# One of eight key tiles of each attention step is transposed by TensorE instead of by DMA

**Trace summary.** How to read it: one execution, slowest core, us unless ns; L and a number is a source line. 1 busy time by engine, 2 the same in 40 slices (tenths; PEclk the granted TensorE clock), 3 DMA queues, 4 the chain that set the end, 5 groups by cost and what they waited for, 6 DMA issues and landing times. The chain is left out here.

```text
span 2206.2 us, 37696 instructions
## 1 busy us (share of the span) xinstructions
PE 1905.9 (86%) x11684; PEld 1310.1 (59%) x11685; DVE 1596.5 (72%) x2737; ACT 1371.5 (62%) x1827; POOL 1091.5 (49%) x675
## 2 busy tenths in 40 slices
PE   5999998899888779899888898988879988983797
PEld 4777775566555555556554565555545555662676
DVE  5434433988787777888876787877778888886664
ACT  3333333877777667778776777776667777783111
POOL 1000004766565555666655565655555666643454
PEclk9999998999999999999999999999999999996899
DMA  4445447999999999999999999999999999997343
GB/s 156 139 158 165 135 146 196 195 196 196 189 192 198 204 207 193 185 196 201 184 195 207 196 194 186 188 199 173 207 208 185 194 194 187 196 209 202 101 143 101
DMA packets 1221425, 402.43 MB, mean 182 GB/s; under 512 B 1110142, under 2 KB 1200766, under 8 KB 1221248
## 3 DMA queue, kind: packets, MB, share of 16 engines
q1 hardware_dynamic: 1214848, 381.21, 88.9%
q0 software_dynamic: 6400, 18.92, 2.7%
HBM read 72.84 MB, written 60.85 MB: 61 GB/s over the span
## 5 line engine op out<-in xcount | busy, mean ns | idle before, releaser
L709 POOL TENSOR_TENSOR a_pos<-bias_by_column,bias_by_row 128x1024 f32<-128x1024 f32 x512 | 972.9, 1901 | 954.5 <-DVE a_tops L836 620.2
L852 DVE SCALAR_TENSOR_TENSOR a_r<-a_pair,a_r 128x1024 f16<-128x1024 f32 x512 | 623.5, 1218 | 195.0 <-ACT a_r L809 155.3
L800 ACT ACTIVATE a_pair<-a_rows,a_neg_top,scales 128x1024 f32<-128x1024 f32 x512 | 617.7, 1206 | 199.7 <-DVE a_tops L836 199.4
L836 DVE CUSTOM_DVE_ANT_0 a_rows<-a_pair,a_pos 128x1024 f32<-128x1024 f32 x512 | 623.0, 1217 | 107.6 <-PE a_pair L69 78.7
L67 PE MATMUL a_o<-a_p,a_v 128*128 128x256 f16 x2048 | 572.7, 280 | 130.8 <-DMA a_p<-a_r 130.8
L809 ACT ACTIVATE a_r<-a_pair 128x1024 f16<-128x1024 f32 x512 | 523.9, 1023 | 209.3 <-DMA a_p<-a_r 189.8
L68 PE MATMUL a_o<-a_p,a_v 128*128 128x256 f16 x2048 | 572.9, 280 | 0.0
L69 PE MATMUL a_o<-a_p,a_v 128*128 128x256 f16 x2048 | 572.6, 280 | 0.0
L67 PE MATMUL a_pair<-k,q 128*128 128x512 f16 x1024 | 402.8, 393 | 83.8 <-DVE a_r L852 37.8
L68 PE MATMUL a_pair<-k,q 128*128 128x512 f16 x1024 | 401.1, 392 | 0.0
L69 PE MATMUL a_pair<-k,q 128*128 128x512 f16 x1024 | 399.6, 390 | 0.0
(11 more groups left out here) (144 smaller groups left out, 1707.5 us busy)
## 6 DMA issues: line engine op xcount, KB each, us to landing
rel_products<-p_rel SPq DMA_DIRECT2D x32, 512.0 KB, 3.1
p_x<-x_t SPq DMA_DIRECT2D x8, 1024.0 KB, 6.2
q_halves<-p_out SPq DMA_DIRECT2D x32, 256.0 KB, 2.6
k_halves<-p_out SPq DMA_DIRECT2D x32, 256.0 KB, 2.6
v_halves<-p_out SPq DMA_DIRECT2D x32, 256.0 KB, 2.3
q<-q_halves SPq DMA_DIRECT2D x32, 256.0 KB, 3.7
k<-k_halves SPq DMA_DIRECT2D x16, 512.0 KB, 4.8
a_v<-v_halves SPq DMA_DIRECT2D x16, 512.0 KB, 5.0
```

Of the source, the lines that this page charges most:

```text
L709: pool.tensor_tensor(pos[c][:, :].rearrange("p (x y) -> p x y", y=SIDE), lw[own][:, k, :].unsqueeze(1).to_broadcast([P, CH // SIDE, SIDE]) ...
L800: act.activation(weights_of(like, s)[:, :], rows[s][:, :], ACT.Exp, bias=neg_top[:, t:t + 1], scale=scales[:, TRUE_LOGITS:TRUE_LOGITS + 1] ...
L836: dve.tensor_tensor_reduce(rows[s][:, :], score_of(like, s)[:, :], pos[c][:, :], 1.0, -3.0e38, ALU.add, ALU.max, tops[:, t, c:c + 1]) \
L852: dve.scalar_tensor_tensor(out=r_both[c][:, 1, :], in0=weights_of(like, s)[:, :], scalar=2.0 ** P_UP, in1=r_both[c][:, 0, :], op0=ALU.mult ...
```

**Timings so far.**

| | before |
|---|---|
| time, median of 3 | 2201.91 us |
| profiled execution: its own time, its span | 2208.1 us, 2206.2 us |
| mean granted TensorE clock, share of full speed | 0.951 |
| busy share of the span: TensorE, DVE, ScalarE, GpSimd | 86%, 72%, 62%, 49% |
| DMA, 800 to 1200 us: moved in all | 77.65 MB |
| of that, 8 each of stores `h` and loads `a_x_own` and `q`, 256 KB each | 6.3 MB |
| 4 loads of `k` and 2 of `a_v`, 512 KB each; 32 of bias, 64 KB each | 5.2 MB |
| the rest, 126 transposes | 66.1 MB |

**Reference program.**

```python
# 4 heads of 128 channels, 4096 tokens
qkv = jnp.einsum('oc,bchw->bohw', w_qkv, _ln_c(x))
q, k, v = map(to_heads, jnp.split(qkv, 3, axis=1))      # (1, 4, 4096, 128)
sim = jnp.einsum('bhid,bhjd->bhij', q * SCALE, k)
sim = sim + rel_pos_bias(q * SCALE, rel_height, rel_width)
attn = jax.nn.softmax(sim, axis=-1)
out = jnp.einsum('bhij,bhjd->bhid', attn, v)
x = x + out.transpose(0, 1, 3, 2).reshape(x.shape)
...
# then each token's row times the W[k] of its bin, added to the token
```

**Patch.** The last of a step's eight key tiles no longer goes through the DMA transpose, which now takes 14 tiles instead of 16. TensorE transposes its two halves, for two steps at once (four transposes), 8 steps behind the scores, into a spare half of the PSUM tensor that also takes the output's transposes; DVE copies the four results to SBUF in one instruction. `a_r` is laid out anew so that the 14 tiles lie together. The transpose of the output and its addition come one step earlier (step 5 instead of 6), since they share the PSUM tensor.

```diff
-    COPY_STEP, TURN_STEP, ADD_STEP, SEE_STEP, SUM_STEP = 5, 6, 6, 7, 6
+    COPY_STEP, TURN_STEP, ADD_STEP, SEE_STEP, SUM_STEP = 5, 5, 5, 7, 6
+    BY_DMA = JPC - 1
+    TAIL_LAG = 8
...
+        r_both = [sb(f"a_r{i}", [P, JPC, 2, P], F16) for i in range(CPT)]
+        p_both = [[sb(f"a_p{i}{c}", [P, BY_DMA, 2, QB], F16) for c in range(CPT)] for i in range(2)]
+        p_tail = [sb(f"a_p_tail{i}", [P, CPT, 2, QB], F16) for i in range(2)]
...
+        tail_ps = turn_ps[:, QB:].bitcast(F16)
...
+                    sp.dma_start_transpose(p_both[n % 2][c][:, :, :, own].rearrange("p j s q -> p (j s) q"),
+                                           r_both[c][:, 0:BY_DMA, :, :].rearrange("p j s k -> p (j s k)")) \
                       .then_inc(turned[c], 16)
...
                         pe.wait_ge(turned[c], 16 * TPQ * (n + 1))
+                        pe.wait_ge(tail_copied, n * PAIRS_PER_BLOCK + CPT // 2 + c // 2 + 1)
...
+                def turn_tails(n, like, s):
+
+                    pe.wait_ge(lo_done, n * STEPS + s + 2)
+                    if like >= 1 or s >= 2:
+                        pe.wait_ge(tail_copied, n * PAIRS_PER_BLOCK + s // 2)
+                    if s == TURN_STEP + 1 and like >= 1:
+                        pe.wait_ge(o_done, n)
+                    c = s % CPT
+                    for i in range(2):
+                        for half in range(2):
+                            k = 2 * i + half
+                            mm = pe.transpose(tail_ps[:, k * P:(k + 1) * P], r_both[c + i][:, BY_DMA, half, :],
+                                              ident_half[:, :])
+                    mm.then_inc(tail_turned, 1)
...
                         if like < NBLK:
                             score(n, like, lap, s)
+                        early = behind(n, like, s, TAIL_LAG)
+                        if early and s % 2 == 0:
+                            turn_tails(*early)
                         if s == TURN_STEP and like >= 2:
                             turn_out(n - 2, like - 2)
...
                     if t or like:
                         act.wait_ge(turned[c], 16 * (n * TPQ + t))
+                        act.wait_ge(tail_turned, n * PAIRS_PER_BLOCK + (s - CPT) // 2 + 1)
...
+                def copy_tails(n, like, s):
+
+                    t, c = divmod(s, CPT)
+                    own = slice(t * P, (t + 1) * P)
+                    dve.wait_ge(tail_turned, n * PAIRS_PER_BLOCK + s // 2 + 1)
+                    if t == 0 and like >= 2:
+                        dve.wait_ge(weighed, (n - 2) * STEPS + 2 * (c + 2))
+                    dve.tensor_copy(p_tail[like % 2][:, c:c + 2, :, own].rearrange("p c s q -> p (c s) q"),
+                                     tail_ps[:, :].rearrange("p (x q) -> p x q", q=P)).then_inc(tail_copied, 1)
...
                         late = behind(n, like, s, LOW_LAG)
                         if late:
                             low(*late)
+                        tails = behind(n, like, s, TAIL_LAG)
+                        if tails and s % 2 == 0:
+                            copy_tails(*tails)
                         if like < NBLK:
                             bias(n, like, s)
```

More of the change, by code:

```diff
@@ L540, in attend @@
     TILES_PER_STEP = JT // STEPS
-    COPY_STEP, TURN_STEP, ADD_STEP, SEE_STEP, SUM_STEP = 5, 6, 6, 7, 6
+    COPY_STEP, TURN_STEP, ADD_STEP, SEE_STEP, SUM_STEP = 5, 5, 5, 7, 6
+    BY_DMA = JPC - 1
+    TAIL_LAG = 8
+    PAIRS_PER_BLOCK = STEPS // 2
     FIRST_LAG, FIRST_STEP = 3, 3
@@ L550, in attend @@
         pos = {c: sb(f"a_pos{c}", [P, CH]) for c in range(CPT)}
-        r_both = [sb(f"a_r{i}", [P, 2, CH], F16) for i in range(CPT)]
-        p_both = [[sb(f"a_p{i}{c}", [P, 2 * JPC, QB], F16) for c in range(CPT)] for i in range(2)]
+        r_both = [sb(f"a_r{i}", [P, JPC, 2, P], F16) for i in range(CPT)]
+        p_both = [[sb(f"a_p{i}{c}", [P, BY_DMA, 2, QB], F16) for c in range(CPT)] for i in range(2)]
+        p_tail = [sb(f"a_p_tail{i}", [P, CPT, 2, QB], F16) for i in range(2)]
+        ident_half = sb("a_ident_half", [P, P], F16)
         tops = sb("a_tops", [P, TPQ, CPT])
@@ L578, in attend @@
         turned = [sem(f"a_turned{c}") for c in range(CPT)]
+        ident_ready = sem("a_ident_ready")
+        tail_turned = sem("a_tail_turned")
+        tail_copied = sem("a_tail_copied")
         weighed = sem("a_weighed")
@@ L653, in turn @@
                     sp.wait_ge(lo_done, n * STEPS + s + 1)
-                    sp.dma_start_transpose(p_both[n % 2][c][:, :, own], r_both[c][:, :, :].rearrange("p s k -> p (s k)")) \
+                    sp.dma_start_transpose(p_both[n % 2][c][:, :, :, own].rearrange("p j s q -> p (j s) q"),
+                                           r_both[c][:, 0:BY_DMA, :, :].rearrange("p j s k -> p (j s k)")) \
                       .then_inc(turned[c], 16)
@@ L761, in weigh @@
                         pe.wait_ge(turned[c], 16 * TPQ * (n + 1))
+                        pe.wait_ge(tail_copied, n * PAIRS_PER_BLOCK + CPT // 2 + c // 2 + 1)
                     for i in range(TILES_PER_STEP):
                         j = s * TILES_PER_STEP + i
-                        mm = split_product(pe, o_ps[:, 0:QB], v_half(j, 0), v_half(j, 1),
-                                           p_both[like % 2][c][:, j % JPC, :], p_both[like % 2][c][:, JPC + j % JPC, :],
-                                           j == 0, j == JT - 1)
-                    mm.then_inc(weighed, 1)
+                        if j % JPC < BY_DMA:
+                            p_hi, p_lo = [p_both[like % 2][c][:, j % JPC, i, :] for i in range(2)]
+                        else:
+                            p_hi, p_lo = [p_tail[like % 2][:, c, i, :] for i in range(2)]
+                        mm = split_product(pe, o_ps[:, 0:QB], v_half(j, 0), v_half(j, 1), p_hi, p_lo, j == 0, j == JT - 1)
+                    mm.then_inc(weighed, 1)
+                def turn_tails(n, like, s):
[11 more added lines that the diff above has]
+                    mm.then_inc(tail_turned, 1)
                 def turn_out(n, like):
                     pe.wait_ge(o_copied, n + 1)
+                    if like < NBLK - 1:
+                        pe.wait_ge(tail_copied, (n + 1) * PAIRS_PER_BLOCK + TURN_STEP // 2 + 1)
+                    else:
+                        pe.wait_ge(tail_copied, (n + 1) * PAIRS_PER_BLOCK)
                     if like >= 1:
@@ L786, in one @@
                             weigh(*late)
+                pe.wait_ge(ident_ready, 1)
                 all_blocks(pe, one)
@@ L791, in _ @@
             def _(act):
+                act.activation(ident_half[:, :], ident[:, :], ACT.Copy).then_inc(ident_ready, 1)
                 def exponent(n, like, s):
@@ L808, in high @@
                         act.wait_ge(turned[c], 16 * (n * TPQ + t))
-                    act.activation(r_both[c][:, 0, :], weights_of(like, s)[:, :], ACT.Copy, scale=2.0 ** P_UP).then_inc(hi_done, 1)
+                        act.wait_ge(tail_turned, n * PAIRS_PER_BLOCK + (s - CPT) // 2 + 1)
+                    act.activation(r_both[c][:, :, 0, :], weights_of(like, s)[:, :].rearrange("p (j k) -> p j k", k=P),
+                                   ACT.Copy, scale=2.0 ** P_UP).then_inc(hi_done, 1)
                 def copy_out(n, like):
@@ L851, in low @@
                     dve.wait_ge(hi_done, n * STEPS + s + 1)
-                    dve.scalar_tensor_tensor(out=r_both[c][:, 1, :], in0=weights_of(like, s)[:, :], scalar=2.0 ** P_UP, in1=r_both[c][:, 0, :],
+                    dve.scalar_tensor_tensor(out=r_both[c][:, :, 1, :],
+                                             in0=weights_of(like, s)[:, :].rearrange("p (j k) -> p j k", k=P),
+                                             scalar=2.0 ** P_UP, in1=r_both[c][:, :, 0, :],
                                              op0=ALU.mult, op1=ALU.subtract).then_inc(lo_done, 1)
+                def copy_tails(n, like, s):
[6 more added lines that the diff above has]
+                                     tail_ps[:, :].rearrange("p (x q) -> p x q", q=P)).then_inc(tail_copied, 1)
                 def denominators(n, like):
```

**Effect.** The edit saved 3.9% of the run time.

The change takes 2115.59 us (median, 2105.81 to 2118.22) against 2200.82 us before (2196.97 to 2203.8): a ratio of 0.9606, 95% interval 0.9571 to 0.964. That is 85 us less; 61 us were forecast.

The account below looks back on a forecast made before the run. DMA transposes were taken to bound the attention at 3.17 us a step; afterwards TensorE and DVE at 2.9 to 3.0, with gaps 3.05. Saving 0.12 us over 512 steps, 61 us, gave 2141 us, range 2085 to 2215.

Parts of the forecast that it names:

- That the DMA sets the pace before the change: In the attention, DMA transposes bound a step of about 3.17 us, with TensorE close behind.
- That the DMA's limit falls with the bytes, by 10.6% to about 2.83 us a step: In the attention, an eighth fewer DMA transposes cut the DMA's limit for a step by 10.6%, if time goes with bytes.
- That TensorE would then need 3.0 us a step: In the attention, two added transposes a step at about 0.10 us each bring TensorE from 2.80 to 3.0 us.
- That the copy takes DVE 0.7 us, so that DVE needs 2.91 us a step: In the attention, a 512-element copy every two steps adds 0.35 us a step to DVE's 2.56.
- That the limit passes from the DMA to TensorE and DVE: After the change, TensorE and DVE bound the attention step, both at 2.9 to 3.0 us.
- That the new handovers leave gaps of 0.05 us a step: Handovers from score to transposes, copy and bias, and the output's earlier transpose, leave gaps, so a step takes 3.05 us.
- The way to a slower kernel: DVE, waiting for TensorE's transposes, bounds the attention loop: a step grows 0.1 us, about 2255 us; slower by over 0.3%: 0.16.
- the 3.05: The forecast attention step in us after the change, gaps included, saving 0.12 us in each of 512 steps.

**Why the direction and range were right and the gain was undersized.**

The kernel was forecast at 2141 us (2085 to 2215) and took 2115.59 us, against 2200.82 us before. The main cause of the gain is that the DMA engines, which set the pace of the attention, have an eighth fewer transposes to make: with all 16 tiles given back to the DMA and all the rest of the change kept, the kernel took 2211.0 us, and with 14 tiles by DMA and nothing done for the last, 2064.28 us. The granted clock rose with the gain, from 0.96 to 0.98 of full speed between 500 and 1800 us, and with all 16 tiles given back it was 0.96; no run held the clock apart, so how much of the 85 us comes by way of it is not shown.

- **That the DMA sets the pace before the change: right.** It was read from a DMA share of 1.09 and from ScalarE's and TensorE's waits for transposes, 43.5 and 29.0 us in 400. The waits fell to 5.3 and 8.9. In three kernels with 16 tiles by DMA, whose TensorE and DVE work differs, it moved 194, 194 and 196 GB/s. The layout of the halves and the earlier output step, run alone, took 2199.94 us, so they are not the cause.
- **That the DMA's limit falls with the bytes, by 10.6% to about 2.83 us a step: near.** With nothing in place of the tile left out, the step fell from 3.144 to 2.864 us, by 8.9%, at 192 GB/s. The DMA relief by itself is thus worth about 139 us (2203.23 to 2064.28), of which the change keeps 85. What takes the rest back is TensorE's path: its transposes, DVE's copies and the handovers between them.
- **That TensorE would then need 3.0 us a step: wrong, and it is the step that undersized the gain.** The sum took TensorE's busy time as if it were all needed (2.80 us) and added two transposes at 0.10 us each. Both terms were too large. The start times and durations in the timeline after the change show it, in a stretch where TensorE runs two steps without a stop at a granted clock of 1.00 (1000 to 1020 us):

```profile
1002.75 0.38 PE L67 MATMUL a_pair<-k,q 128*128 128x512 f16 x1
...
1004.04 0.39 PE L793 MATMUL a_turn<-a_ident_half,a_r 128*128 128x128 f16 x4
1004.26 0.27 PE L67 MATMUL a_o<-a_p,a_v 128*128 128x256 f16 x1
1004.37 0.27 PE L68 MATMUL a_o<-a_p,a_v 128*128 128x256 f16 x1
...
1005.58 0.38 PE L67 MATMUL a_pair<-k,q 128*128 128x512 f16 x1
...
1008.18 0.38 PE L67 MATMUL a_pair<-k,q 128*128 128x512 f16 x1
```

  Four transposes hold TensorE for 1004.26 - 1004.04 = 0.22 us, 0.055 each or 0.11 a step, and a product shown as 0.27 us lets the next one begin after 0.11. The step with the transposes takes 1005.58 - 1002.75 = 2.83 us, the next one, without them, 2.60: a mean of 2.72 us, an estimated 2.77 at the mean clock of 0.98, where the sum had 3.0. The kernels bear it out: the change came to 2.973 us a step, and with two more tiles left out of the DMA's work but TensorE's the same, the step was (1843.4 - 367.4)/511 = 2.889 us, well under 3.0. The Trainium skill, "Trainium Kernel Development and Optimization", section "Performance Expectations", says that matmul busy time is a bad measure of how close a kernel is to roofline, the limit of the hardware, because matmuls are pipelined. These starts agree.
- **That the copy takes DVE 0.7 us, so that DVE needs 2.91 us a step: wrong in size.** It took 0.416 us, so by the same sum DVE needs 2.77. The estimate came from 32-bit operations. A copy of 16 elements took 160 ns, so an element of the 512 costs (416 - 160)/496 = 0.52 ns, against (1217 - 344)/896 = 0.97 ns for the 32-bit operations it was estimated from. The Trainium skill, "VectorE: DVE Perf Modes", section "Why PSUM operands drop a tier", has an operand in PSUM at up to double rate and 32-bit data from there at single rate; the two slopes agree. With the copy cut to 160 ns the kernel took 2113.3 us, so its length isn't what costs.
- **That the limit passes from the DMA to TensorE and DVE: half right.** The DMA's rate did fall, to 185 GB/s between 500 and 1800 us. But with two more tiles taken from the DMA the kernel took 2072.69 us, 43 us less than the change. After the change the DMA still costs time, beside the chain between the engines. ScalarE's waits between 500 and 1800 us show the shift, first with 14 tiles and nothing done for the last, then after the change:

```profile
ACT a_pair L831 <- DVE a_tops L868: 126.7, 184, 6.8
ACT a_r L840 <- DMA a_p<-a_r: 92.3, 91, 3.4
```

```profile
ACT a_pair L838 <- DVE a_tops L876: 186.1, 207, 8.8
...
ACT a_r L848 <- DMA a_p<-a_r: 20.4, 20, 3.4
```

  With TensorE's path ScalarE waits less for transposes and more for DVE's bias addition.
- **That the new handovers leave gaps of 0.05 us a step: too small.** The path costs 2.973 - 2.864 = 0.11 us a step, and most of that is neither the copy's length nor three of the four transposes.
- **The way to a slower kernel, that DVE, waiting for the transposes ahead of every second bias, becomes the bound: it did not come.** The wait is there, 10.2 us in 400, 13 times in 66 copies, but the 19.5 us that the bias waited for scores before are gone. TensorE's path as a whole does cost 51 us, more than the 11 us that it costs with 16 tiles by DMA (2211.0 us with it, 2199.94 without), where the engines wait for transposes anyway. Neither the copy's length (2113.3 us with a short copy, 3 us of gain within the intervals) nor three of the four transposes (2106.06 us without them, about 10 us) is most of it. The rest is put down to the handovers by elimination; it was not isolated.

So the DMA as what set the pace, and the direction, held. The gain came out at 85 us for 61, or 0.171 us a step over all 512 for 0.12, because TensorE's floor of 3.0 us was too high; part of the miss is also the stretch, as between 800 and 1200 us, from which the sum was made, the step came to 3.03 us, near the 3.05. That the forecast still came near is partly luck. With TensorE at 2.72 and DVE at 2.77 the same sum goes by the DMA's 2.83 and the gaps' 0.05, 2.88 us a step, and gives about 2053 us, farther from 2115.59 than 2141 was: the oversized terms stood in for handovers that were priced too low.

**What to carry to other kernels.**

When the DMA rate stays the same while the engines' work changes, price a relief by bytes, and then check for the next limit by starts, not by busy time: the distance from one matmul's start to the next is what an added matmul costs TensorE, and it costs the kernel that much only where TensorE sets the pace. A detour around a saturated queue is nearly free while the queue is the limit (11 us here) and costs more once the queue is relieved (51 us). Price it beside the relieved queue.

**What had not been expected of the hardware.**

The DMA's ceiling showed as a rate, 194 to 196 GB/s over three kernels with 16 tiles and 192 with 14 and no added path. Four 16-bit transposes of 128 x 128 went through TensorE in 0.22 us between other products, and DVE's copy of 16-bit results out of PSUM ran at 0.52 ns an element.
